# Moving the chunk numbers, the last units and the late table in a two-layer graph and expert kernel

**Profile.** How to read it: one execution, slowest core, us unless ns; L and a number is a source line. 1 busy time by engine, 2 the same in 40 slices (tenths; PEclk the granted TensorE clock), 3 DMA queues, 4 the chain that set the end, 5 groups by cost and what they waited for, 6 DMA issues and landing times. The chain is left out here.

```text
span 511.5 us, 12840 instructions
## 1 busy us (share of the span) xinstructions
PE 455.9 (89%) x3750; PEld 424.9 (83%) x3750; DVE 373.3 (73%) x1545; ACT 357.6 (70%) x975; POOL 299.3 (59%) x303
## 2 busy tenths in 40 slices
PE   4999999999999867589999999999999999999994
PEld 3878888888888666589998898898898898898894
DVE  3699999999999777776666666666666666666661
ACT  3777788788876626267677677677777777777763
POOL 0736777777776754776554554554554555455454
PEclk9999999999999979799999999999999999999998
DMA  8945576765553121222212222222121222122110
GB/s 232 293 117 182 182 218 203 217 196 164 151 161 96 62 64 54 72 83 75 75 62 64 61 66 63 69 70 59 57 74 63 62 67 69 50 64 70 49 39 9
DMA packets 66899, 52.20 MB, mean 102 GB/s; under 512 B 10680, under 2 KB 62530, under 8 KB 66832
## 3 DMA queue, kind: packets, MB, share of 16 engines
q1 hardware_dynamic: 56736, 34.19, 23.8%
q0 software_dynamic: 9088, 17.07, 9.3%
q10 hardware_dynamic: 1008, 0.14, 0.2%
HBM read 30.53 MB, written 22.66 MB: 104 GB/s over the span
## 5 line engine op out<-in xcount | busy, mean ns | idle before, releaser
L489 POOL DMA_INDIRECT out_rows<-ob,out_ids x156 | 157.6, 1010 | 133.1 <-DVE ob L1028 88.1
L582 ACT ACTIVATE gT<-bank,wbuf 128x256 f32<-128x256 f32 (+1 forms) x368 | 132.5, 443 | 76.6 <-PE bank L1254 36.3
L480 POOL DMA_INDIRECT rows_by_group<-row,pos x128 | 126.2, 986 | 60.0 <-issue 39.8
L1268 PE MATMUL bank<-wbuf,gT 128*128 128x128 f32 x1248 | 154.5, 275 | 0.4 <-ACT gT L582 0.4
L1268 PEld LDWEIGHTS bank<-wbuf,gT 128*128 128x128 f32 x1248 | 147.2, 192 | 0.6 <-ACT gT L582 0.6
L1254 PE MATMUL bank<-xsT,w1buf 128*128 128x256 f32 x768 | 107.6, 289 | 9.6 <-DVE xsT L1019 6.9
L1254 PEld LDWEIGHTS bank<-xsT,w1buf 128*128 128x128 f32 x768 | 96.1, 191 | 12.4 <-issue 12.2
L1028 DVE TENSOR_TENSOR ob<-bank,xb 128x256 f32<-128x256 f32 (+1 forms) x92 | 34.9, 380 | 67.0 <-PE bank L1268 66.9
L519 ACT ACTIVATE gz<-xin,bias,rstd 128x128 f32<-128x128 f32 x128 | 52.4, 481 | 0.2 <-DVE bias L685 0.2
L1231 PE MATMUL bank<-tab,xs 128*128 128x128 f32 x156 | 33.9, 285 | 17.6 <-DVE xs L982 8.7
L982 DVE TENSOR_SCALAR xs<-rows 128x128 f32<-128x128 f32 x156 | 49.1, 349 | 0.0
(11 more groups left out here) (145 smaller groups left out, 677.9 us busy)
## 6 DMA issues: line engine op xcount, KB each, us to landing
rows<-rows_by_group SPq DMA_DIRECT2D x64, 132.0 KB
xin<-in_x SPq DMA_DIRECT2D x32, 256.0 KB, 3.7
ain<-in_adj SPq DMA_DIRECT2D x32, 256.0 KB, 4.0
rows_by_group<-pad_rows SPq DMA_DIRECT2D x14, 264.0 KB
out_rows<-ob,out_ids POOLq DMA_INDIRECT x156, 2.3
rows_by_group<-row,pos POOLq DMA_INDIRECT x128, 2.6
rows<-rows_by_group SPq DMA_DIRECT2D x28, 66.0 KB
experts<-in_L_ffn_W SPq DMA_DIRECT2D x1, 1024.0 KB, 6.1
```

The costliest lines, as they stand in the source:

```text
L480: pool.indirect_dma_start(rows_dram, bass.IndirectOffsetOnAxis(ap=pos[:, pair % 4, g:g + 1], axis=0), row[:, r, b, E:E + ROW], None).then_ ...
L489: pool.indirect_dma_start(out, bass.IndirectOffsetOnAxis(ap=out_ids[:, c % (2 * BUFS), j:j + 1], axis=0), ob[:, m, j], None, bounds_check= ...
L582: last = act.activation(gT[:, t, s, h, 0:size], ps_h[t][s][:, h, 0:size], ACT.Gelu, bias=wbuf[:, m, s, PACK - HT + h:PACK - HT + h + 1])
L1268: last = pe.matmul(ps_y[t][:, j], gT[:, t, s, h, j * P:(j + 1) * P], wbuf[:, m, s, HID + h * P:HID + (h + 1) * P], start=s + h == 0, stop= ...
```

**Old kernel.**

| | before |
|---|---|
| median of three runs | 515.08 us |
| the profiled execution | 513.63 us, of which the span that the profile shows is 511.5 |
| PE busy | 455.9 us (89%) |
| DVE busy | 373.3 us (73%) |
| ACT busy | 357.6 us (70%) |
| POOL busy | 299.3 us (59%) |
| PE in slices of 12.8 us | 90% or more in most; 80, 60, 70, 50, 80 and 90% in the six slices from 166 to 243 us |

**Computes.**

```python
h    = layer_norm(layer_norm(x), gamma, beta)             # two norms, one behind the other
x    = x + layer_norm(x) + relu((adj @ h) @ W_rel + b_rel + h @ W_root)
n    = layer_norm(x)
idx  = top_k(n @ Wg + bg, 2)                              # two of eight experts for each token
y    = sum over the two experts e of  gelu(n @ W1[e] + b1[e]) @ W2[e] + b2[e]
out  = x + y
```

**Change tried.**

- **Numbers.** Each chunk's numbers are loaded by themselves, one chunk ahead: on DVE two numbers in front of `finish(c-4)` (function `numbers_of`), on ACT one number behind `chunk_xT(c-1)` and in front of the Gelu of chunk c-2 (`experts_of`). For chunks 0 and 1 ACT copies both experts' weights and DVE none (`AHEAD = 2`); ACT does so among the last units.
- **Last units.** DVE's slot 33 is taken apart. Products of unit 31 come directly behind unit 30's slot; chunks 0 and 1 are normed within that slot; the steps of the last two pairs of units (14 and 15) and the late table become one list `last_pairs`, whose steps are set one by one between other work (`steps`).
- **PE.** `chunk_transpose(1)` and `up(0)` go ahead of the counts of pair 13; `up(1)` goes ahead of the ranks of pair 14; the counts of pair 14 and the ranks and counts of pair 15 go behind `down` of chunks 1, 2 and 3.
- **ACT.** The square roots of the last two units go behind `gelus(1)`.
- **Late table.** It must be done by chunk 11 (`DROPS`), not 8; the second bank comes in at chunk 15 (`FREE7`), not 12.

```diff
-DROPS = 8
-FREE7 = 12
+DROPS = 11
+FREE7 = 15
...
-BATCH = 4
+AHEAD = 2
...
+            def experts_of(c):
+
+                chosen[c] = values(mybir.EngineType.Activation, c, slice(1 if c < AHEAD else 2, 3, 1), E - 1)
...
+                if n == UNITS - 2:
+                    act.wait_ge(s_tbm, 16)
+                    act.wait_ge(s_exp, 16 * EXPERT_LOADS)
+                    act.wait_ge(s_b2, 2)
+                    experts_of(0)
+                    weights(0, 0)
+                if n == UNITS - 1:
+                    weights(0, 1).then_inc(s_w2, 1)
+                    experts_of(1)
+                if n == UNITS:
+                    weights(1, 0)
...
+            weights(1, 1).then_inc(s_w2, 1)
             chunk_xT(0)
-            second_weights(1)
             conv_relu(UNITS - 1)
             row_ids_and_means1(UNITS - 1)
+            chunk_xT(1)
+            act.activation(gelu_warm[:, :], zero_g[:, 0:1], ACT.Gelu)
+            experts_of(2)
+            gelus(0)
+            weights(2, 1).then_inc(s_w2, 1)
+            chunk_xT(2)
+            experts_of(3)
+            gelus(1)
             stds2(UNITS - 2)
-            chunk_xT(1)
             stds2(UNITS - 1)
...
+                if c + 1 < CHUNKS:
+                    if c + 1 == EARLY:
+                        act.wait_ge(s_tbm, 32)
+                    experts_of(c + 1)
                 gelus(c - 1)
...
             def prepare(c):
-                if c % BATCH == 0:
-                    numbers.extend(values(mybir.EngineType.DVE, c, 1, 2, [E - 1, NG - 1]))
-                e, g = numbers[2 * c:2 * c + 2]
...
+            products_copied(UNITS - 1)
+            low_part(0)
+            rstds2(UNITS - 3)
+            for b in range(UB):
+                x1(UNITS - 2, b)
+                if b % 2:
+                    steps(1)
...
+            for c in range(2, CHUNKS + 4):
+                spots = {2: (0, 2, 0), 3: (0, 0, 3), 4: (3, 3, 3), 5: (3, 0, 0), 6: (2, 0, 0)}.get(c, (2, 2, 2))
+                if c > 2 and c < CHUNKS:
+                    numbers_of(c)
+                if c >= 4:
+                    finish(c - 4)
+                steps(spots[0])
                 if c < CHUNKS:
                     if c == DROPS:
-                        for _ in table:
+                        for _ in rest:
                             pass
                     if c == DROPS + 2:
                         drops()
-                    if c == EARLY:
-                        dve.wait_ge(s_tbm, 32)
                     prepare(c)
-                for _ in range(3):
-                    next(table, None)
-                if c - 1 < CHUNKS:
+                steps(spots[1])
+                if 3 <= c <= CHUNKS:
                     low_part(c - 1)
-                for _ in range(3):
-                    next(table, None)
+                steps(spots[2])
...
             back(UNITS - 2)
             conv(UNITS - 1)
+            chunk_transpose(1)
+            up(0)
             counts(PAIR_UNITS - 3)
-            chunk_transpose(1)
             back(UNITS - 1)
-            up(0)
+            up(1)
+            chunk_transpose(2)
             ranks(PAIR_UNITS - 2)
-            up(1)
-            counts(PAIR_UNITS - 2)
-            chunk_transpose(2)
             down(0)
...
                 down(c - 2)
+                if c == 3:
+                    counts(PAIR_UNITS - 2)
+                if c == 4:
+                    ranks(PAIR_UNITS - 1)
+                if c == 5:
+                    counts(PAIR_UNITS - 1)
```

More of the change, by code:

```diff
@@ L364, in build, with values @@
         block = ctx.enter_context(nc.Block())
[L366 to L371, removed]
+        def values(engine, c, columns, top):
+            at = chunk_tab[0:1, 4 * c + columns.start:4 * c + columns.stop:columns.step]
+            _, v = nc.values_load_multi_w_load_instructions(at, [engine])
+            return [nc.s_assert_within(w, 0, top,
                                        skip_runtime_bounds_check_because="the table holds numbers of experts and groups")
-                    for i, w in enumerate(v)]
+                    for w in v]
         def loaded(n):
@@ L550, in conv_relu, with weights @@
                 act.activation(cT[:, n % 2], ps_c, ACT.Relu, bias=const_root[:, 0:1]).then_inc(s_cT, 1)
-            second = []
-            def second_weights(c):
+            chosen = {}
+            def experts_of(c):
+                chosen[c] = values(mybir.EngineType.Activation, c, slice(1 if c < AHEAD else 2, 3, 1), E - 1)
+            def weights(c, s):
                 m = c % BUFS
@@ L575, in gelus @@
                 t, m, size = c % 2, c % BUFS, tiles(c) * P
-                act.wait_ge(s_w, c + 1)
+                if c >= AHEAD:
+                    act.wait_ge(s_w, c + 1 - AHEAD)
                 act.wait_ge(s_h, c + 1)
@@ L963, in drops @@
                 dve.wait_ge(s_rep, 5)
-            numbers = []
+            numbers = {}
             def first_weights(c, e):
@@ L1000, in chunk_rest, with numbers_of @@
                 last.then_inc(s_xb, 1)
+            def numbers_of(c):
+                if c == EARLY:
+                    dve.wait_ge(s_tbm, 32)
+                numbers[c] = values(mybir.EngineType.DVE, c, slice(3 if c < AHEAD else 1, 4, 2), NG - 1)
             def prepare(c):
-                if c % BATCH == 0:
-                    numbers.extend(values(mybir.EngineType.DVE, c, 1, 2, [E - 1, NG - 1]))
-                e, g = numbers[2 * c:2 * c + 2]
-                first_weights(c, e)
+                e, g = numbers[c]
+                first_weights(c, nc.s_assert_within(e, 0, E - 1, skip_runtime_bounds_check_because="the table holds experts"))
                 chunk_normed(c)
@@ L1065, in slot @@
                     mark(pair)
+                if n == UNITS:
+                    chunk_normed(0)
                 if n < UNITS:
@@ L1075, in slot @@
                 some(1)
+                if n == UNITS:
+                    chunk_normed(1)
                 if 3 <= n:
@@ L1089, in _ @@
             early = early_table()
-            for n in range(UNITS + 2):
+            for n in range(UNITS + 1):
                 slot(n, early if n >= 2 * EARLY_PAIRS + 6 else iter(()))
[L1092 to L1100, removed]
@@ L1101, in _, with last_pairs @@
-            last_pair = PAIR_UNITS - 1
+            for _ in early:
+                pass
+            def last_pairs():
+                yield from top2(PAIR_UNITS - 2)
+                mark(PAIR_UNITS - 2)
+                yield
+                ranks_of_own(PAIR_UNITS - 2)
+                yield
+                positions(PAIR_UNITS - 2)
+                yield
+                rstds2(UNITS - 2)
+                rstds2(UNITS - 1)
+                yield
+                yield from top2(PAIR_UNITS - 1)
+                mark(PAIR_UNITS - 1)
+                yield
+                ranks_of_own(PAIR_UNITS - 1)
+                yield
+                positions(PAIR_UNITS - 1)
+                yield
+                yield from late_table()
@@ new lines, in _, with steps @@
+            rest = last_pairs()
+            def steps(k):
+                for _ in range(k):
+                    next(rest, None)
+            products_copied(UNITS - 1)
[5 more added lines that the diff above has]
+                    steps(1)
+            dve.wait_ge(s_b2, 3)
+            numbers_of(0)
+            chunk_rest(0, numbers[0][0])
+            steps(1)
+            low_part(1)
@@ L1102, in _ @@
+            steps(1)
+            for b in range(0, UB, 2):
+                stats2(UNITS - 2, b)
+                steps(1)
             for b in range(UB):
                 x1(UNITS - 1, b)
+                steps(1)
+            means2(UNITS - 2)
             for b in range(0, UB, 2):
                 stats2(UNITS - 1, b)
[L1106 to L1110, removed]
-            means2(UNITS - 1)
@@ new lines, in _ @@
+            numbers_of(1)
+            steps(1)
+            numbers_of(2)
+            steps(1)
+            chunk_rest(1, numbers[1][0])
+            means2(UNITS - 1)
+            for c in range(2, CHUNKS + 4):
[5 more added lines that the diff above has]
+                steps(spots[0])
@@ L1240, in up @@
                     pe.wait_ge(s_cT, UNITS)
-                pe.wait_ge(s_w, c + 1)
+                if c >= AHEAD:
+                    pe.wait_ge(s_w, c + 1 - AHEAD)
                 pe.wait_ge(s_w2, c + 1)
@@ L1301, in _ @@
             conv(UNITS - 1)
+            chunk_transpose(1)
+            up(0)
             counts(PAIR_UNITS - 3)
-            chunk_transpose(1)
             back(UNITS - 1)
-            up(0)
+            up(1)
+            chunk_transpose(2)
             ranks(PAIR_UNITS - 2)
-            up(1)
-            counts(PAIR_UNITS - 2)
-            chunk_transpose(2)
             down(0)
[L1311 to L1316, removed]
+            for c in range(3, CHUNKS + 2):
                 if c < CHUNKS:
```

25 lines of the change are left out of this document (5 added, 20 removed).

**Effect.** New time over old: 0.9409, so faster.

The changed kernel takes 484.59 us (median of four runs, 483.87 to 485.10) against 514.95 for the kernel before, run beside it: a ratio of 0.9409, 95% interval 0.9393 to 0.9425. Its profiled execution took 484.72 us with a span of 482.8; the two profiled executions are 28.9 us apart, the medians 30.4.

A forecast was written before the change was run, and what follows sets the result against it. PE was taken to set the steady rate, stalled by DVE's batch loads; in the transition engines wait in turn. 21.8 + 7.1 = 28.9 us off 515.08 gave 486 us, range 481 to 490 (chance 0.70).

The forecast's parts named there:

- The steady part: Chunk 20 to chunk 84: PE loses 1.28 us at each of 17 batch loads; removing them gains 21.8 us (bounds 0, 24).
- The price and cover of the loads: DVE's load of two takes 0.47 us under 0.90 of cover, ACT's of one 0.25; cost nothing.
- The floor of about 600 ns: Skill's price for such a load, not adopted; by it ACT needs 35.7 us for twelve chunks, total near 490.5.
- The transition: From the last units to `up(15)`: new order and one batch less bring it 7.1 us earlier (bounds 0 and 16).
- the wait for POOL: DVE at `finish(4)` waits 8 to 9 us for chunk 0's second scatter, until 219.0; PE's clock falls.
- the transition gives nothing: Rival: the path positions(15), POOL, `finish(4)` holds the transition without gain; 490 to 493 us, chance 0.14.
- ACT as the bound: Rival: ACT's loads show over 0.56 us each on its path; 497 halfway, 508 at 0.89 each; chance 0.05.
- The fixed price: Rival: a load costs the same whatever it brings, two numbers stalling DVE 1.58 us like eight; 541 us, chance 0.05.
- No wait for POOL: Rival: positions(15) or the scatter's landing comes early enough, `finish(4)` up to 9 us sooner; 477 us, chance 0.06.
- Later edits at no cost: One PSUM bank to chunk 15 and the late table done in round 10 cost nothing; without cover 0.2 us in three rounds.

The follow-up runs named there:

- one_move: Kernel before, with only DVE's batch of eight numbers moved from behind `finish` to in front of it; 484.91 us, ratio 0.9416.
- eights_each: Changed kernel, with DVE loading eight numbers (two used) in front of `finish` for each chunk from chunk 16 on; 485.25 us, ratio 0.9420.
- sixteens_each: Changed kernel, with DVE loading sixteen numbers (two used) in front of `finish` for each chunk from chunk 16 on; 597.38 us, ratio 1.1602.
- numbers_only: Kernel before, its order kept, with the changed kernel's loads on DVE and ACT from chunk 4 on; 484.12 us, ratio 0.9418.
- order_only: Changed kernel's order, with batches of four chunks' numbers again from chunk 4 on, DVE's behind `finish`; 514.89 us, ratio 1.0009.
- eight_outs: Changed kernel, with the output buffer `ob` eight chunks deep in place of four; 476.76 us, ratio 0.9255.
- behind_finish: Changed kernel, with DVE's load of two numbers behind `finish` instead of in front from chunk 12 on; 488.65 us, ratio 0.9504.

**Why the prediction came out where it did.**

The forecast was 486 us and 28.9 off; measured were 484.59, and 28.9 (profiled executions) to 30.4 off (medians). One of the two terms of the sum was wrong in its cause, so that the sum came so close is in part luck.

*The steady part* held in its mechanism, and its term was too small: 23.8 us where 21.8 stood. A batch cost (195.25 - 174.70)/15 = 1.37 us and not 1.28, since the three rounds without a gap, 8.80 us, began with a product that had itself been waiting; a free triple takes 8.74. 17 batches at 1.37 are 23.3; chunk 88, left out, gave 0.6 (up(84) to up(88) takes 12.03 us before and 11.42 in the changed kernel).

*The price and cover of the loads.* 0.512 and 0.277 us stand where 0.47 and 0.25 were taken. The cover was put at 0.90 us, counted from the start of `low_part`; one_move and eights_each show 1.85 hidden but for 0.05 to 0.5 us, sixteens_each 3.66 not. The load starts while the chunk's first data instructions still run, so the cover is most of a round, by sixteens_each 2.91 less 0.88.

The floor of about 600 ns for such a load (the Trainium skill, "DMA: Bandwidth & Descriptors", section "Latency and other measured facts") does not agree with these 0.277 and 0.512 us for a table in SBUF, and the measurement decides. Of the gain from unrolling fourfold little shows: on ACT four numbers take 0.89 us, and four loads of one would take 1.11; on DVE sixteen take 3.62, eight 1.83, two 0.51.

*The transition: this step failed.* Of its 7.1 us the prediction set 5.8 down to the new order (up(11) from 243.49 to 237.7) and 1.3 to one batch. Its chain was close up to `finish(4)`: positions(13) ends at 178.87 (178.6 forecast), positions(14) at 192.06 (191.5), positions(15) at 204.53 (204.2), and `finish(4)` starts at 219.15 (219.0) behind a wait of 7.77. Behind it, up(11) came at 238.99 and not 237.7, and to up(15) it took another 14.3 us and not 13.4, so up(15) fell at 253.29 and not 251.1: 4.9 earlier than 258.18. Worse than that size is what it was held against. The 243.49 of before holds the stalls of the batches of chunks 4, 8 and 12, which go with the loads, and their end was credited to the order. numbers_only, with the old order, has its up(11) at 238.39, 73.5 us behind positions(12), where the changed kernel has 73.4 and the kernel before 77.8:

```profile
238.39 1.66 PE L1266 MATMUL bank<-xsT,w1buf 128*128 128x256 f32 x12
```

So the gain of that stretch is not the order's: order_only reaches up(18) no earlier than the kernel before, numbers_only gains the whole 5 us there, and one_move, which keeps the batches and only moves them, nearly as much (4.7). The four batch loads that no longer stand behind `finish` pay it. The order's earlier start is real, and the wait for POOL that the prediction named in `finish(4)` gives all of it back, with the round at half clock behind it: eight_outs takes away the wait for the output buffer alone, and 7.8 us come out. The terms' errors, 2.0 too little in the steady part and 2.3 too much in the transition, cancel in the sum.

*The rivals.* That the transition gives nothing has a true core, of the order, and a wrong price: 490 to 493 assumed that the batches there were free. ACT as the bound does not come even with 0.89 us in every chunk (484.40). The fixed price falls with 1.83 us at no cost in every chunk. No wait for POOL, at 477, is what eight_outs gives, by other means.

*Later edits at no cost* held to within some tenths of a us. PE has no wait behind 262 us, but these edits act before that. `drops`, four instructions on DVE (239.17 to 240.18) that use the late table, now stands in round 13, and with one PSUM bank still in use `chunk_transpose(13)` waits for `low_part(12)`:

```profile
242.81 0.41 PE L1272 MATMUL bank<-tab,xs 128*128 128x128 f32 x2 [0.37 <-DVE xsT L1034]
```

From up(11) to up(12) it takes 4.05 us, where numbers_only takes 3.42; but there `drops` stands in round 10, and up(8) to up(9) takes 3.80. No run tests these edits by themselves.

**What to carry to other kernels.**

Where an engine must read a number into a register, put the read ahead of the engine's next wait on a slower engine, not right behind it: ahead of it, 1.83 us a chunk were free; behind it, 0.51 cost 4 us in the kernel and 1.88 every fourth chunk cost 30. The cover has an end: 3.66 us a chunk made the read itself the bound. Before an order of work is credited with a gain, run the order without the other edits: here it was worth nothing until the buffer that it ran into was made deeper. A chain that ends in a new wait names the next edit.

**What the runs showed of the hardware that I had not expected.**

A load of numbers took 0.277 us for one, 0.512 for two, 0.89 for four, 1.83 to 1.88 for eight and 3.62 for sixteen, so about 0.22 us for each further number, and little is saved by reading many at a time. The sequencer began a load while four (one_move) and six (changed kernel) data instructions that stand before it in the list had yet to start (the last of them at 285.62, with the load at 284.8, and at 288.25, with the load at 287.1). Behind a `finish` that had waited, it began with it (289.7 in behind_finish).
